# Packing the short tile with tile 1, and transposing the halves of two tiles in one product

**Profile.** How to read it: one execution, slowest core, us unless ns; L and a number is a source line. 1 busy time by engine, 2 the same in 40 slices (tenths; PEclk the granted TensorE clock), 3 DMA queues, 4 the chain that set the end, 5 groups by cost and what they waited for, 6 DMA issues and landing times.

```text
span 126.4 us, 2984 instructions; the slowest of 8 cores (126.0 to 127.1 us)
## 1 busy us (share of the span) xinstructions
PE 120.2 (95%) x1072; PEld 100.1 (79%) x1072; DVE 85.8 (68%) x328; ACT 80.5 (64%) x118; POOL 65.4 (52%) x91
## 2 busy tenths in 40 slices
PE   5999999999999999899999898999999999999991
PEld 2244999999899888676877776789887899899990
DVE  3620669889699999979898799655785467163221
ACT  6940001366948799999999879994888610652500
POOL 8300246952989660017970007798897606959000
DMA  3999989991000000000000100001010020030101
GB/s 78 223 300 315 336 280 307 250 277 50 0 5 0 0 8 0 3 3 0 5 0 5 34 0 0 5 0 41 13 34 0 0 67 31 0 114 31 62 31 62
DMA packets 4845, 9.39 MB, mean 74 GB/s; under 512 B 600, under 2 KB 2456, under 8 KB 4832
## 3 DMA queue, kind: packets, MB, share of 16 engines
q1 hardware_dynamic: 4784, 9.18, 24.5%
q10 hardware_dynamic: 48, 0.04, 0.1%
HBM read 7.61 MB, written 1.20 MB: 70 GB/s over the span
## 4 chain that ended last, share of the span: by engine, by line
PE 71%; ACT 11%; issue 7%; DVE 6%; DMA 3%; ACTq 0%; DVEq 0%
PE ring_ps L562 18%; PE ring_ps L722 14%; PE ring_ps L710 12%; PE ring_ps L588 8%; ACT relu L798 7%; PE ring_ps L546 5%; DMA first_sb<-in_first 3%; PE scores_ps L632 3%; PE ring_ps L648 2%; ACT rows L782 2%; PE ring_ps L581 2%; PE scores_ps L538 2%; PE ring_ps L582 1%; PE ring_ps L680 1%; PE ring_ps L681 1%
## 5 line engine op out<-in xcount | busy, mean ns | idle before, releaser
L798 ACT ACTIVATE relu<-scores_ps,c_prob 98x1568 uint16<-98x1568 f32 x24 | 37.6, 1566 | 2.4 <-PE scores_ps L632 2.4
L862 POOL TENSOR_TENSOR rs<-mv_all,halfneg 128x2 f32<-128x2 f32 (+1 forms) x21 | 15.9, 772 | 24.4 <-DVE mv_all L1017 24.4
L562 PE MATMUL ring_ps<-first_sb,x_sb 128*128 128x192 f32 x132 | 23.3, 329 | 0.0
L883 POOL TENSOR_TENSOR expd<-econst,below 128x8 f32<-128x8 f32 x13 | 21.0, 1636 | 2.5 <-DVE below L1138 2.5
L562 PEld LDWEIGHTS ring_ps<-first_sb,x_sb 128*128 128x128 f32 x132 | 21.2, 190 | 0.6
L722 PE MATMUL ring_ps<-w_sb,hid 128*128 128x192 f32 x104 | 19.0, 330 | 0.0
L722 PEld LDWEIGHTS ring_ps<-w_sb,hid 128*128 128x128 f32 x104 | 16.7, 191 | 0.3
L856 POOL TENSOR_SCALAR nm<-mv_all 128x2 f32<-128x2 f32 (+1 forms) x14 | 4.6, 327 | 22.4 <-DVE mv_all L1017 22.3
L772 ACT ACTIVATE n_hi<-ring_ps 128x256 fp32r<-128x256 f32 (+2 forms) x14 | 5.0, 358 | 17.0 <-PE ring_ps L582 17.0
L1096 DVE TENSOR_SCALAR prob<-relu 98x1568 bf16<-98x1568 uint16 x24 | 13.5, 569 | 3.0 <-ACT relu L798 2.5
L826 ACT ACTIVATE hid<-ring_ps,small_sb 128x416 f32<-128x416 f32 (+3 forms) x16 | 9.1, 580 | 3.8 <-PE ring_ps L710 3.4
(11 more groups left out here) (157 smaller groups left out, 310.7 us busy)
## 6 DMA issues: line engine op xcount, KB each, us to landing
x_sb<-in_x SPq DMA_DIRECT2D x11, 384.0 KB, 8.0
out<-out_sb SPq DMA_DIRECT2D x12, 96.0 KB, 1.7
first_sb<-in_first SPq DMA_DIRECT2D x3, 352.0 KB, 6.6
h_all<-in_raw SPq DMA_DIRECT2D x1, 768.0 KB, 12.7
h_all<-in_raw SPq DMA_DIRECT2D x1, 512.0 KB
w_sb<-in_w SPq DMA_DIRECT2D x1, 384.0 KB
small_sb<-in_small SPq DMA_DIRECT2D x1, 367.5 KB, 10.3
n_c<-n_b SPq DMA_DIRECT2D x1, 128.0 KB, 2.2
```

What stands on the lines that cost most here:

```text
L562: last = pe.matmul(dst, x_sb[:, t % X_RING, j, :], token_weights(j), start=j == 0, stop=t in BIAS_BY_DVE and j == KC - 1)
L798: act.activation(relu16[:, u % 2], scores_ps[0:KEYS, :, 0:2 * SEQ], ACT.Relu, scale=c_prob[0:KEYS, :]).then_inc(relu_out, 1)
L862: pool.tensor_tensor(rs[k][:, tiles], mv[k][:, tiles, 1], halfneg[:, 0:tiles.stop - tiles.start], ALU.pow).then_inc(pool_rs[k], 1)
L883: pool.tensor_tensor(expd[:, t], econst[:, :], below[:, t], ALU.pow).then_inc(pool_exp, 1)
```

**Timings so far.**

| | before |
| --- | --- |
| time, median of 3 | 132.02 us |
| the profiled execution's own time | 129.29 us |
| its span, 8 cores | 126.0 to 127.1 us |
| busy, core 1: TensorE / VectorE / ScalarE / GpSimd | 120.2 / 85.8 / 80.5 / 65.4 us |

**Computes.**

```python
h = layernorm(patches(x) @ W.T + b) * ln_w + ln_b          # 196 tokens an image, 768 -> 192
n = layernorm(h)
q, k, v = split(n @ Wqkv.T)                                # 12 heads of 16, each fake-quantized (round, clip)
attn = fake_quant(q @ k.T / 196); out = fake_quant(attn @ v)
h = h + out @ Wproj.T + bproj
n = layernorm(h)
route = softmax((n @ enc_w + enc_b) @ sw_w + sw_b)         # 8 experts, one is taken per token
h = h + max(route) * (gelu(n @ w1[e] + b1[e]) @ w2[e] + b2[e])
```

**Patch.** The packed transfers put tile 0's 32 columns directly ahead of tile 1's 128. The product for tile 0 reads 128 columns from there (its own 32 and the first 96 of tile 1), so that it is as wide as all others; what it makes in rows 32 to 127 of its bank is not read. One filler product goes. A pair of tiles that begins at an even tile above 0 is "stacked": its second halves (64 channels each) lie side by side in the normed buffer, and one product transposes both, to partitions 0 to 63 and 64 to 127. ScalarE's copy and VectorE's subtraction of that half are then two each, and for the odd tile high and low part change places in n_b. GpSimd writes the odd tile in two pieces. The copy of the high part to n_c is issued per pair and not per part, with two transfers for a stacked pair. Two memsets at the start and one small VectorE instruction of the router setup go. The order on all engines and the order of banks are new.

```diff
-FIRST_WARMS = [1, 1, 1]
+FIRST_WARMS = [1, 1, 0]
...
-    "embed": [0, 1, 2, 3, 4, 5, 7, 8, 10, 16, 20, 24, 28],
-    "turn2": [6, 9, 21, 25, 34, 55, 62],
+    "embed": [0, 1, 2, 3, 4, 5, 7, 8, 9, 11, 21, 25, 41],
+    "turn2": [6, 10, 24, 26, 39, 55, 60],
...
-    "router": [50],
+    "router": [17],
...
+def stacked(kind, g):
+
+    tiles = TURNS[kind][g]
+    return len(tiles) == 2 and tiles[0] % 2 == 0 and tiles[0] > 0
...
+def copies(g):
+
+    if not stacked(2, g):
+        return [(slice(0, LO), turn_cols(2, g))]
+    return [(slice(LO * n, LO * n + LO), tile_cols(t)) for n, t in enumerate(TURNS[2][g])]
...
         def packed_tile(t, j):
-            start, count = (2 * EMBED, TT) if t else (2 * EMBED + 2 * TT, SHORT)
-            return first_sb[:, j // 2, start + count * (j % 2):start + count * (j % 2 + 1)]
+            start = 2 * EMBED + (SHORT + TT) * (j % 2) + SHORT * t
+            return first_sb[:, j // 2, start:start + TT]
...
+            def copy_high(g):
+
+                sync.wait_ge(act_hi[2], g + 1)
+                p = part_of(TURNS[2][g][0])
+                for rows, cols in copies(g):
+                    sync.dma_start(n_c[0:LO, cols].bitcast(f32), n_b[rows, cols].bitcast(f32)).then_inc(copied[p], 16)
...
-                        pe.matmul(bank_of("embed", t)[rows_of(t), 0:EMBED], packed_tile(t, j), token_weights(j),
+                        pe.matmul(bank_of("embed", t)[:, 0:EMBED], packed_tile(t, j), token_weights(j),
                                   start=j == 0, stop=False)
...
+                if stacked(kind, g):
+                    ident = piece("ident", TT)
+                    for n, t in enumerate(TURNS[kind][g]):
+                        pe.wait_ge(pool_xn[kind], t + 1)
+                        pe.transpose(ps[:, TT * n:TT * (n + 1)], slot_of(src, t)[:, 256 * n:256 * n + 128], ident)
+                    pe.transpose(ps[:, 256:256 + TT], slot_of(src, t)[:, 128:256], ident).then_inc(turned[kind], 1)
+                    return
...
-                act.activation(n_b[0:LO, cols], ps[0:LO, 256:256 + count], ACT.Copy).then_inc(act_hi[kind], 1)
+                if stacked(kind, g):
+                    for n, t in enumerate(TURNS[kind][g]):
+                        here = slice(LO * n, LO * n + LO)
+                        last = act.activation(n_b[here, tile_cols(t)], ps[here, 256:256 + TT], ACT.Copy)
+                else:
+                    last = act.activation(n_b[0:LO, cols], ps[0:LO, 256:256 + count], ACT.Copy)
+                last.then_inc(act_hi[kind], 1)
...
+                if stacked(k, g) and t % 2 == 1:
+                    pieces = [(256, slice(0, 128)), (EMBED, slice(128, EMBED))]
+                else:
+                    pieces = [(EMBED * (t % 2), slice(0, EMBED))]
...
-                setup(dve.memset(r_split[LO:128, 1, 1].bitcast(f32), 0.0), False)
-                setup(dve.memset(wq_lo_b[LO:128, :].bitcast(f32), 0.0), False)
...
+                if stacked(kind, g):
+                    for n, t in enumerate(TURNS[kind][g]):
+                        here, there = slice(LO * n, LO * n + LO), slice(LO - LO * n, 128 - LO * n)
+                        last = dve.tensor_tensor(n_b[there, tile_cols(t)], ps[here, 256:256 + TT],
+                                                 n_b[here, tile_cols(t)].bitcast(f32), ALU.subtract)
```

More of the change, by code:

```diff
@@ L46 @@
 WARMS = 6
-FIRST_WARMS = [1, 1, 1]
+FIRST_WARMS = [1, 1, 0]
 BETWEEN_WARMS = [1, 0, 0]
 PLAN = {
-    "embed": [0, 1, 2, 3, 4, 5, 7, 8, 10, 16, 20, 24, 28],
-    "turn2": [6, 9, 21, 25, 34, 55, 62],
[L54 to L58, removed]
-    "router": [50],
[L60 to L64, removed]
+    "embed": [0, 1, 2, 3, 4, 5, 7, 8, 9, 11, 21, 25, 41],
+    "turn2": [6, 10, 24, 26, 39, 55, 60],
+    "rows": [12, 13, 14, 18, 19, 28, 31, 32, 34, 44, 50, 51, 65, 67, 71],
+    "values": [15, 22, 38, 46, 53, 56, 63, 77],
+    "scores": [16, 20, 23, 27, 30, 33, 37, 40, 42, 45, 49, 52, 57, 62, 66, 70, 74, 78, 82, 86, 90, 93, 99, 102],
+    "router": [17],
+    "heads": [29, 43, 48, 58, 69, 87, 94, 105],
+    "project": [35, 36, 47, 54, 61, 72, 73, 75, 91, 97, 98, 107, 108],
+    "turn3": [59, 64, 80, 85, 109, 111, 114],
+    "logits": [68, 89, 113, 118],
+    "spread": [76, 96, 117, 122],
+    "up": [79, 81, 83, 84, 100, 101, 103, 104, 119, 120, 121, 123, 124, 125, 128, 129],
+    "down": [88, 92, 95, 106, 110, 112, 115, 116, 126, 127, 130, 131, 132],
@@ L65 @@
     "set_zero": [0],
     "set_bias": [1],
[L67 to L99, removed]
[4 rows of a table removed]
@@ L104 @@
-    "rest_q": [10],
-    "rest_p": [15],
+    "stats1": [2, 3, 8, 13, 20, 25, 39, 41, 47, 57, 76, 86, 109],
+    "moments1": [4, 5, 14, 16, 22, 27, 44, 51, 52, 60, 83, 91, 110],
+    "weighted": [6, 7, 18, 19, 29, 32, 48, 54, 59, 64, 93, 103, 119],
+    "embedding": [9, 10, 21, 26, 34, 36, 58, 61, 71, 73, 99, 107, 120],
+    "stats2": [11, 12, 23, 30, 37, 42, 62, 65, 72, 79, 105, 111, 130],
+    "moments2": [15, 17, 28, 33, 38, 49, 69, 70, 84, 90, 115, 116, 132],
+    "biased": [24, 35, 40, 46, 50, 68, 78, 106],
@@ new lines @@
+    "set_scales": [31],
+    "low2": [43, 45, 81, 82, 104, 137, 141],
+    "clip_rows": [53, 55, 56, 66, 75, 85, 92, 94, 98, 122, 131, 144, 165, 171, 176],
+    "clip_values": [63, 97, 113, 126, 138, 143, 170, 193],
+    "clip_scores": [67, 74, 77, 88, 89, 95, 100, 108, 114, 124, 127, 135, 145, 147, 148, 164, 168, 174, 178, 180, 188, 202, 205, 206],
+    "set_router": [80],
+    "clip_heads": [87, 112, 123, 152, 155, 179, 195, 207],
+    "residual": [96, 102, 125, 134, 140, 159, 163, 166, 186, 198, 200, 208, 210],
@@ new lines @@
+    "stats3": [101, 118, 128, 136, 157, 160, 167, 169, 194, 199, 201, 209, 214],
+    "moments3": [117, 121, 129, 139, 158, 161, 172, 173, 197, 203, 204, 213, 215],
+    "set_sel": [133],
+    "low3": [142, 146, 175, 177, 216, 217, 226],
+    "choice": [149, 150, 151, 153, 154, 156, 162, 181, 182, 184, 185, 187, 189, 192, 219, 220, 221, 222, 223, 225, 227, 229, 230, 231, 232, 233, 234, 236],
+    "sum_exp": [183, 212, 237, 238],
+    "finish": [190, 191, 196, 211, 218, 224, 228, 235, 239, 240, 241, 242, 243],
@@ new lines @@
+    "round_q": [0],
+    "high2": [1, 3, 15, 16, 26, 40, 43],
+    "round_p": [2],
+    "rows_evac": [4, 5, 6, 9, 11, 18, 21, 22, 24, 31, 36, 37, 49, 51, 54],
+    "values_evac": [7, 13, 28, 33, 39, 41, 50, 68],
+    "relu": [8, 12, 14, 17, 20, 23, 25, 27, 29, 32, 35, 38, 42, 46, 48, 53, 55, 57, 61, 65, 67, 70, 72, 74],
+    "round_w": [10],
+    "heads_evac": [19, 30, 34, 45, 52, 66, 69, 76],
+    "high3": [44, 47, 59, 64, 79, 80, 81],
+    "spread_evac": [56, 71, 82, 86],
+    "gelu": [58, 60, 62, 63, 73, 75, 77, 78, 83, 84, 85, 87, 88, 89, 90, 91],
[4 rows of a table added]
@@ L106 @@
+    "rest_q": [11],
+    "rest_p": [17],
     "rest_w": [23],
[3 rows of a table removed]
-    "power": [47, 54, 55, 56, 57, 58, 59, 65, 72, 73, 74, 75, 76],
[3 rows of a table added]
+    "power": [45, 54, 55, 56, 57, 58, 65, 67, 72, 73, 74, 75, 76],
     "packed": [0, 1, 2],
@@ L116 @@
     "expert_weights": [15],
-    "copy_high": [18, 19, 22, 25],
-    "store": [20, 21, 23, 24, 26, 27, 28, 29, 30, 31, 32, 33, 34],
+    "copy_high": [18, 19, 21, 22, 25, 28, 30],
+    "store": [20, 23, 24, 26, 27, 29, 31, 32, 33, 34, 35, 36, 37],
     "relu_dve": [],
 }
-BANKS = [0, 1, 2, 3, 0, 1, 2, 3, 0, 1, 3, 2, 0, 1, 2, 0, 3, 2, 0, 1, 3, 2, 3, 0, 1, 2, 3, 0,
[3 rows of a table removed]
+BANKS = [0, 1, 2, 3, 0, 1, 2, 3, 1, 0, 3, 1, 2, 3, 0, 2, 1, 3, 0, 2, 3, 0, 2, 3, 2, 1, 0, 3,
[3 rows of a table added]
 PIECES = [("tok_b", EMBED), ("ln_w", EMBED), ("ln_b", EMBED), ("ident", TT), ("ramp", EXPERTS), ("bound", 6), ("scal", 5), ("b1", FC),
@@ L244, in turn_cols, with groups_of @@
     return slice(tile_cols(tiles[0]).start, tile_cols(tiles[-1]).stop)
+def stacked(kind, g):
+    tiles = TURNS[kind][g]
+    return len(tiles) == 2 and tiles[0] % 2 == 0 and tiles[0] > 0
 def turns_until(kind, col):
     return turn_of(kind, tiles_until(col) - 1) + 1
+def groups_of(p):
+    return sorted({turn_of(2, t) for t in PARTS[p]})
+def copies(g):
+    if not stacked(2, g):
+        return [(slice(0, LO), turn_cols(2, g))]
+    return [(slice(LO * n, LO * n + LO), tile_cols(t)) for n, t in enumerate(TURNS[2][g])]
 def tiles_of(kind, g):
@@ L345, in vit_tower_kernel @@
         h0 = sb("h0", [TT, NT, EMBED], f32)
-        xn2 = sb("xn2", [TT, N_RING, EMBED], f32)
-        xn3 = sb("xn3", [TT, N_RING, EMBED], f32)
+        xn2 = sb("xn2", [TT, N_RING // 2, 2 * EMBED], f32)
+        xn3 = sb("xn3", [TT, N_RING // 2, 2 * EMBED], f32)
         n_hi = sb("n_hi", [128, TOK], f32r)
@@ L423, in vit_tower_kernel @@
         stored = [sem(f"stored{r}") for r in range(O_RING)]
-        SET_ZERO, SET_BIAS, SET_SCALES, SET_ROUTER, SET_SEL = 9, 18, 29, 34, 35
+        SET_ZERO, SET_BIAS, SET_SCALES, SET_ROUTER, SET_SEL = 7, 16, 27, 31, 32
         ROUND_Q, SCALE_P, ROUND_P, ROUND_W = 1, 2, 3, 4
@@ L446, in vit_tower_kernel, with slot_of @@
```

(42 more changed lines are left out.)

**Effect.** New time over old: 1.0086, so slower.

| | before | after |
| --- | --- | --- |
| median of 20 runs each | 130.84 us | 131.51 us |
| ratio of times, 95% interval | | 1.0086 (1.0058 to 1.0115) |
| spans of the 8 cores, profiled execution | 126.0 to 127.1 us | 127.0 to 129.3 us |
| busy TensorE / VectorE / ScalarE / GpSimd, core 1 | 120.2 / 85.8 / 80.5 / 65.4 us | 119.4 / 87.7 / 83.0 / 68.7 us |

The kernel became slower by 0.86%, about 1.1 us; the forecast was 1.6 us faster. It is luck that 131.51 us lies inside the forecast range of 129.2 to 131.9: the range was built on 132.02 us, the median of three runs of the kernel before, whose median over twenty runs is 130.84 us. (Each ratio here compares undisturbed runs of one chip with those of the kernel before on the same chip; the before's median was 130.8 to 132.1 us from chip to chip.)

The account below looks back on a forecast made before the run. TensorE was taken as the limit, starting late. 132.02 - 1.6 (packing) - 0.6 (transposes) + 0.5 (ScalarE, VectorE) = 130.3, rounded up to 130.4 us for the ring of banks; range 129.2 to 131.9 us.

Parts of the forecast that it names:

- The packed products cost 0.49 us because widths alternate: Start, from 7.62 us: eight embedding products, all 128 wide, take about 2.64 us; tile 2 starts 1.6 us earlier.
- Each stacked pair saves one transpose: TensorE, stacked pairs: one transpose of four dropped, 0.11 us each, 1.0 us for nine pairs, 0.6 us counted.
- ScalarE and VectorE lose 0.5 us: Middle, 55 to 70 us: split copies and subtractions lengthen ScalarE's and VectorE's work; three pairs, 0.5 us lost.
- The norm in two and the additional copies to n_c both have slack: Odd tile's norm as two GpSimd instructions, and more transfers to n_c: both have slack, no term in the sum.
- The new order counts as zero: The changed order of work: counted as zero in the sum.
- The way to a slower kernel that I named: Split copies and longer GpSimd norm enter every pair's chain, TensorE idles in attention: about 133.2 us; slower by over 0.5%: 0.11.

**Why the prediction was wrong.**

The main cause of the slowdown, the largest single part of it: stacking a pair needs two transfers to n_c, and the new order puts the store of tile 0 ahead of four of these in the queue of transfers. The store waits for its result until about 91 us. The copies, whose data is there by 85 us, are then begun between 91.07 and 93.44 us (core 1), the last lands at 95.3 us, and the expert products wait. With the copies moved ahead of that store and nothing else changed, the kernel went from 1.0086 to 0.9992 of the time before. With no pair stacked it took 0.9906; adding only the second transfer a pair to that took it to 1.0128, and moving those transfers ahead of the store gave 0.9928.

The Trainium skill, "DMA: Bandwidth & Descriptors", Anatomy of one DMA — SWDGE (gpsimd) path, says that a transfer's semaphore wait is made on the issuing sequencer before it is dispatched. The trace agrees: the store's wait held back everything behind it in the program, and no copy was issued between 70.5 and 91.07 us.

Point by point:

- The packed products cost 0.49 us because widths alternate, I wrote; at 0.33 us each tile 2 starts 1.6 us earlier. Right: 0.34 us each, and 1.45 us earlier on core 1, 1.6 us in the median of the cores. But not all of it lasts, as I had assumed: in the changed kernel TensorE then waits 0.3 to 0.8 us for input tiles on six of eight cores. The packing alone in the old order took 0.9915 of the time before, 1.1 us less.
- Each stacked pair saves one transpose, of which I counted 0.6 us. The product is saved, 0.11 us a pair, but no time: TensorE waits 1.0 to 1.2 us in all between the products of the pairs for the odd tile's norm, and with stacking the stretch from the first to the 23rd of ScalarE's 24 copies of attention scores is 0.85 us longer, not shorter.
- ScalarE and VectorE lose 0.5 us. About right in size: with their work made twice and nothing stacked, the kernel took 0.9942 instead of 0.9906, though the intervals overlap, and the cores that were granted the full clock throughout took 126.5 instead of 126.0 us.
- The norm in two and the additional copies to n_c both have slack. This is the step that failed, on the copies: a term that I put at nothing costs 0.75 us at one place in the trace and 0.9% of the time, which is what the kernel lost against before. I looked at the time a transfer takes (about 2 us) and not at what stands ahead of it in the new order. For the norm it held when that was tried by itself: 0.9874.
- The new order counts as zero. Alone it cost 1.0105; with the packing and no stacking the kernel took 0.9906, beside 0.9915 in the old order, so there no cost can be seen. But it holds the place of the store, and by that it is half of the main cause.

The way to a slower kernel that I named, ScalarE, VectorE and the norm in the chain of every pair, was not the main one, though a part of the loss lies there. That 131.51 us falls into my range of 129.2 to 131.9 comes from a starting value of 132.02 us that was 1.2 us too high.

What stays open: with the copies moved, the kernel is at 0.9992, and without stacking at 0.9906. Cores at full clock took 127.3 and 126.0 us. Of the 0.85 us that the score copies show of this, the work made twice on ScalarE and VectorE gives 0.3; the rest appears only when the pairs are stacked. TensorE's wait for the odd tile's norm stands there, but it was not isolated, and without stacking TensorE waits 1.0 us for another thing (VectorE's n_b). In the old order, where no store stood ahead of those copies, stacking cost 2.5 points, with an interval of over one point to each side; on the core at full clock the score copies show 1.3 us of it, and 0.35 us lie behind the last of them. The second transfer a pair cost 2.2 points (2.9 us) of time, where cores at full clock show 1.4 us in their span and 1.5 us at the place of the wait; the rest was not found.

**What to carry to other kernels.**

- A queue of transfers is an engine with a program order. When its order is new, ask of every transfer what the ones ahead of it wait for; a transfer with ready data behind a store with a late result is late by all of that. Cutting it in two then doubles an issue time that had been hidden: with two copies behind the store the expert products did not wait, with four they waited on seven of eight cores.
- Saving a product on the fullest engine is worth its rate (0.11 us here), and each additional instruction on the others costs its fixed part (about 0.15 us on ScalarE and VectorE, 0.4 us on GpSimd). Count the instructions that a merge adds before the ones it saves.
- Products of unlike widths in turn are worth looking for: 0.15 us a product, for the eight that stood on the chain at the start.
- Take the starting value from as many runs as the result will have. Three runs gave 132.02 us and twenty gave 130.84, a difference as large as the effect.

**What the runs showed of the hardware.**

- One f32 product of 192 columns cost 0.49 us when 32-column and 128-column weights alternated, and 0.33 to 0.34 us when all were 128 wide.
- One transfer from SBUF to SBUF behind others of its kind mostly took 0.46 to 0.65 us to issue, and one of the four on core 1 took 1.10 us. The last of the four landed 1.85 to 1.87 us after its issue began on three cores and 2.5 to 3.3 us after it on four. The Trainium skill, in the section on DMA named above, gives about 2.0 us as the fixed time of a transfer, for those that GpSimd issues. These were issued by SyncE; three of the seven are near that figure, and four took longer.
- Single cores fell to about half clock in the middle of the kernel, with TensorE full, after 6 us in which it had been busy for 1.72, 1.84 and 1.92 of each 2 us. Core 5 after (the windows view: busy us of each engine, granted clock, share of DMA, GB/s):

```profile
72.00:74.00 2.00, 2.00 (x38) 1.42 (x37) 1.60 (x8) 1.40 (x4) 0.12 (x1) 0.61 0.03 8
74.00:76.00 2.00, 2.00 (x11) 2.00 (x8) 1.11 (x5) 1.68 (x2) 1.52 (x1) 0.53 0.00 0
76.00:78.00 2.00, 2.00 (x25) 1.69 (x25) 1.48 (x6) 1.37 (x2) 0.47 (x2) 1.00 0.00 0
```

  From 72 to 76 us it was granted 0.61 and 0.53, near the lower level of 1.2 GHz, after which it was back at 2.4 GHz. Over the changed kernel's runs behind the ratio, cores with one such dip span 129.3 us in the median and cores without 128.0. As the time is that of the slowest of eight cores, this scatter of 1.3 us is as large as the effects studied here. It also bears on the ratios: such dips are in 15 of 128 spans of the changed kernel, and in 193 of 296 of the kernel before in the runs beside the experiments. Why the kernels differ in this is not known.
